# Attention output with V as the stationary tile, from fp32 products to three rounded ones

### Which function is being tuned?

```python
q = jnp.einsum('bxy,iyk->bxik', x, Wq).reshape(h, b, t, hs)
k = jnp.einsum('bxy,iyk->bxik', x, Wk).reshape(h, b, t, hs)
v = jnp.einsum('bxy,iyk->bxik', x, Wv).reshape(h, b, t, hs)
wei = jnp.einsum('hbqd,hbkd->hbqk', q, k) * hs ** (-0.5)
causal = jnp.tril(jnp.ones((t, t), dtype=bool))
wei = jnp.where(causal, wei, -jnp.inf)
wei = jax.nn.softmax(wei, axis=-1)
out = jnp.einsum('hbqk,hbkd->hbqd', wei, v)
out = out.reshape(b, t, h * hs)
out = out @ proj_w.T + proj_b
```

### Which lines change?

The probabilities are written in fp32, masked, copied to a rounded tile (ScalarE) and subtracted to a low tile (GpSimd). V is loaded for each group, split in the same manner (ScalarE, VectorE), and is the stationary tile of 65 columns; probabilities stream as the moving operand, in three products. The output comes as 65 x 512, with the denominators in its last row: ScalarE evacuates it to o_raw and den_row, the denominators go by DMA to 64 partitions, are inverted there by VectorE, and come back over DRAM as a broadcast to all partitions, to be multiplied by VectorE. The result is the transposed operand of the projection, so the eight transposes and the round trip of the output over DRAM are gone. Probability buffers go from four to two, and ticks are placed anew.

```diff
-SLOTS = 4
+SLOTS = 2
...
-    "trans_o": [9, 10], "proj_o": [10, 11], "trans_h2": [27],
-    "gate": [28, 29], "up": [28, 32], "trans_hq": [34, 43], "down": [38, 44],
...
+    "values": [3, 7, 7, 9, 11, 13, 16, 17, 19, 21, 23, 25, 27, 29, 31, 33, 35, 37, 41, 41],
+    "max1": [2, 3, 3, 4, 7, 9, 10, 12], "trans_max1": [16], "max0": [24, 25, 26, 27, 28, 31, 32, 34],
+    "trans_max0": [36], "proj": [1, 4, 10, 17, 22, 28], "trans_qk": [3, 8, 12, 19], "trans_h": [31],
+    "proj_o": [13, 16], "trans_h2": [27], "gate": [28, 29], "up": [28, 32], "trans_hq": [34, 42],
...
+    "p": [1, 3, 5, 7, 9, 11, 13, 15, 17, 19, 21, 23, 25, 27, 29, 31, 33, 35, 37, 39], "m1": [14], "m0": [36],
+    "tok": [0, 5, 10, 17, 24, 29], "qk": [2, 8, 12, 18], "h": [35], "o": [7, 21, 28, 41], "v": [38, 44],
+    "oT": [9, 13], "h2T": [25], "tanh": [27, 29], "hqT": [36, 41], "prepare": [0, 0, 9, 28, 49, 64, 79],
...
+    "max1": [0, 1, 2, 2, 6, 8, 11, 12], "max0": [20, 20, 22, 23, 28, 31, 32, 37], "v": [39, 47],
+    "invert": [24, 44], "normalize": [46, 50], "qk": [1, 8, 12, 18], "h": [37], "stats1": [18], "norm1": [25],
+    "oT": [11, 13], "residual": [13, 14], "norm2": [19], "quant_h2": [19, 19, 21, 21], "h2T": [23],
...
-POOL_AT = {"ln1": [29], "rs2": [5]}
+POOL_AT = {
+    "p": [1, 3, 5, 6, 9, 11, 13, 15, 17, 19, 21, 23, 25, 27, 29, 31, 33, 35, 39, 39], "ln1": [25, 25, 25],
+    "rs2": [18],
+}
 SP_AT = {
-    "x": [9], "dup": [17, 20], "v_store": [25, 28], "v_load": [32], "m1": [19], "m0": [34],
-    "o_store": [13, 21, 39, 40], "o_load": [2], "x_again": [9], "y": [47],
-    "prepare": [3, 4, 11, 11, 28, 45, 68],
+    "x": [12], "dup_q": [21, 41], "dup_k": [16], "v_store": [25, 28], "v_load": [29, 39], "m1": [13],
+    "m0": [33], "den": [10, 21, 28, 43], "r_store": [26, 45], "r_load": [26, 47], "x_again": [12], "y": [47],
...
+
+            def den_load(p, g, ch):
+
+                sp.wait_ge(oraw_ok, p.at(12, 6 * g + 3 * ch + 3))
+                sp.dma_start(den[HT * ch:HT * ch + HT, g, :],
+                             den_row[:, :].rearrange("o (n a) -> o n a", a=TA)).then_inc(den_in, 16)
+
+            def r_store(p, g):
+
+                sp.wait_ge(rden_ok, p.at(2, g + 1))
+                for ch in range(2):
+                    n = HT // 2
+                    sp.dma_start(r_scr[g][:, n * ch:n * ch + n].rearrange("i (t a) -> i t a", a=TA),
+                                 rden[HT * ch:HT * ch + HT, g, :]).then_inc(r_out, 16)
+
+            def r_load(p, g):
+
+                at0 = in_register(sp, p.at(64, 32 * g + 32))
+                at1 = in_register(sp, p.at(2, g))
+                sp.wait_ge(r_out, at0)
                 if positive(at1):
-                    sp.wait_ge(o_out[1], at1)
-                if positive(at2):
-                    sp.wait_ge(post, at2)
-                sp.dma_start(o_tok, o_scr[p.par]).then_inc(o_in, 16)
...
+            def lo_p(p, gr, u):
+                k = UNITS * gr + u
+                pool.wait_ge(phi_ok, p.at(20, k + 1))
+
+                if positive(p.at(20, k + 1 - SLOTS)):
+                    pool.wait_ge(pv_ok, p.at(20, k + 1 - SLOTS))
+                n = UCOLS[u]
+                g.tensor_tensor(p_lo[:, u % SLOTS, 0:n], probs[:, u % SLOTS, 0:n],
+                                p_hi[:, u % SLOTS, 0:n].bitcast(F32), ALU.subtract).then_inc(plo_ok, 1)
 
...
+            def hi_p(p, g, u):
+                k = UNITS * g + u
+                if u in DIAG:
+                    act.wait_ge(tri_ok, p.at(12, 6 * g + DIAG.index(u) + 1))
+                else:
+                    act.wait_ge(exp_ok, p.at(20, k + 1))
+
+                if positive(p.at(20, k + 1 - SLOTS)):
+                    act.wait_ge(pv_ok, p.at(20, k + 1 - SLOTS))
+                a.copy(p_hi[:, k % SLOTS, 0:UCOLS[u]], probs[:, k % SLOTS, 0:UCOLS[u]]).then_inc(phi_ok, 1)
...
+            def hi_v(p, g):
+                act.wait_ge(v_in[g], p.at(16, 16))
+
+                if positive(p.at(20, UNITS * (g + 1) - 20)):
+                    act.wait_ge(pv_ok, p.at(20, UNITS * (g + 1) - 20))
+                a.copy(v_hi[:, g, :, 0:D], v_pos[:, :, :]).then_inc(vhi_ok, 1)
+
+            def evac_o(p, g, ch):
+                act.wait_ge(pv_ok, p.at(20, UNITS * g + CHUNK_END[ch] + 1))
+
+                if positive(p.at(2, g - 1)):
+                    act.wait_ge(o_ok, p.at(2, g - 1))
+                if positive(p.at(64, 32 * g + 16 * ch)):
+                    act.wait_ge(den_in, p.at(64, 32 * g + 16 * ch))
+                n = HT // 2
+                src = po[0:D, :].rearrange("d (n j b) -> d b j n", j=H // 2, b=2)
+                for b in range(2):
+                    a.copy(o_raw[D * b:D * b + D, g, :, n * ch:n * ch + n], src[:, b, :, :]).then_inc(oraw_ok, 1)
+                a.copy(den_row[:, :].rearrange("o (i n) -> o i n", i=H),
+                       po[D:D + 1, :].rearrange("o (n i) -> o i n", i=H)).then_inc(oraw_ok, 1)
+
...
+            def invert(p, g):
+                dve.wait_ge(den_in, p.at(64, 32 * g + 32))
+
+                if positive(p.at(64, 32 * g - 32)):
+                    dve.wait_ge(r_out, p.at(64, 32 * g - 32))
+                v.reciprocal(rden[:, g, :], den[:, g, :]).then_inc(rden_ok, 1)
+
+            def normalize(p, g):
+                dve.wait_ge(r_in, p.at(64, 32 * g + 32))
+                dve.wait_ge(oraw_ok, p.at(12, 6 * g + 6))
+
+                if positive(p.at(2, 0)):
+                    dve.wait_ge(hqT_ok, p.at(2, 0))
+                to = o_tok[:, 0:HD].rearrange("p (j n) -> p j n", n=P)[:, :, HT * g:HT * g + HT]
+                v.tensor_tensor(to, o_raw[:, g, :, :], r_all[:, :, :], ALU.mult).then_inc(o_ok, 1)
 
             def lo_oT(p, u):
                 dve.wait_ge(oThi_ok, p.at(2, u + 1))
-                v.tensor_tensor(t_lo[:, :], pF[0][:, :], t_hi[:, :].bitcast(F32), ALU.subtract).then_inc(oTlo_ok, 1)
+                v.tensor_tensor(t_lo[:, :], o_tok[:, 512 * u:512 * u + 512], t_hi[:, :].bitcast(F32),
...
+            def lo_v(p, g):
+                dve.wait_ge(vhi_ok, p.at(2, g + 1))
+                v.tensor_tensor(v_lo[:, g, :, 0:D], v_pos[:, :, :], v_hi[:, g, :, 0:D].bitcast(F32),
+                                ALU.subtract).then_inc(vlo_ok, 1)
...
             def values(p, g, u):
                 k = UNITS * g + u
-                if k == 0:
-                    pe.wait_ge(v_in, p.at(32, 32))
+                if u == 0:
+                    pe.wait_ge(vlo_ok, p.at(2, g + 1))
                 if u in (0, 3):
 
-                    if positive(p.at(4, 2 * g + u // 3)):
-                        pe.wait_ge(o_ok, p.at(4, 2 * g + u // 3))
-                if u in DIAG:
-                    pe.wait_ge(tri_ok, p.at(12, 6 * g + DIAG.index(u) + 1))
-                else:
-                    pe.wait_ge(exp_ok, p.at(20, k + 1))
+                    if positive(p.at(12, 6 * g + u)):
+                        pe.wait_ge(oraw_ok, p.at(12, 6 * g + u))
+                pe.wait_ge(phi_ok, p.at(20, k + 1))
                 for kt, q0, n, o in UNIT[u]:
-                    for i in range(n // P):
-                        t = q0 // P + i
-                        last = mm(po[:, t % 4, :], probs[:, k % SLOTS, o + P * i:o + P * (i + 1)],
-                                  v_pos[:, p.par, g, kt, :], start=(u in (0, 3) and i == 0), stop=(kt == t),
-                                  skip_group_check=True)
+                    mm(po[0:D + 1, q0 % 512:q0 % 512 + n], v_hi[:, g, kt, :], p_hi[:, k % SLOTS, o:o + n],
+                       start=u in (0, 3), stop=False, skip_group_check=True)
+                    mm(po[0:D + 1, q0 % 512:q0 % 512 + n], v_lo[:, g, kt, :], p_hi[:, k % SLOTS, o:o + n],
+                       start=False, stop=False, skip_group_check=True)
+                pe.wait_ge(plo_ok, p.at(20, k + 1))
+                for kt, q0, n, o in UNIT[u]:
+                    last = mm(po[0:D + 1, q0 % 512:q0 % 512 + n], v_hi[:, g, kt, :], p_lo[:, k % SLOTS, o:o + n],
+                              start=False, stop=u in CHUNK_END, skip_group_check=True)
                 last.then_inc(pv_ok, 1)
-
...
-            def trans_o(p, u):
-                if u == 0:
-                    if isinstance(p.index(), int) and p.index() == 0:
-
-                        pe.wait_ge(prep_lo, split_count(len(CH)))
-                    pe.wait_ge(o_in, p.at(16, 16))
-
-                    if positive(p.at(2, 0)):
-                        pe.wait_ge(hqlo_ok, p.at(2, 0))
-                else:
-                    pe.wait_ge(oTlo_ok, p.at(2, 1))
-                for k in range(4):
-                    b = 4 * u + k
-                    last = tr(pF[0][:, k * P:(k + 1) * P], o_tok[:, b * P:(b + 1) * P], ident[:, :])
-                last.then_inc(oT_ok, 1)
 
```

More of the change, by code:

```diff
@@ L41 @@
 TA = P // H
-OOUT = 2 * 4 * 16
+HT = P // 2
 FH = [0, 3 * P, FF]
@@ L172, in adaln_block @@
     v_scr = nc.dram_tensor("v_scr", (2, P, HD), F32, kind="Internal").ap()
```

(126 more changed lines are left out.)

187 lines of the change are left out of this document (91 added, 96 removed), and 4 rows, old and new, of the table DVE_AT.

### What did one profiled run look like?

How to read it: one execution, slowest core, us unless ns; L and a number is a source line. 1 busy time by engine, 2 the same in 40 slices (tenths; PEclk the granted TensorE clock), 3 DMA queues, 4 the chain that set the end, 5 groups by cost and what they waited for, 6 DMA issues and landing times.

```text
span 1884.8 us, 38752 instructions
## 1 busy us (share of the span) xinstructions
PE 1755.5 (93%) x11902; PEld 1538.2 (82%) x11902; DVE 1381.9 (73%) x2871; ACT 737.8 (39%) x1430; POOL 271.9 (14%) x523
## 2 busy tenths in 40 slices
PE   2589999999999999999999999999999999999984
PEld 1378888888888888888888888888888888888873
DVE  4676777777777777777778777777777777778764
ACT  1233343444434344444344444443444444344420
POOL 0011111111111111111111111111111111111110
PEclk7688999999999999999999999999999999999996
DMA  6232332332323223332322332323223332322311
GB/s 146 59 76 76 87 85 58 82 90 76 86 79 92 60 73 89 81 81 79 92 75 60 89 89 77 83 82 88 65 72 89 81 81 78 93 79 56 82 42 32
DMA packets 199834, 147.95 MB, mean 78 GB/s; under 512 B 159992, under 2 KB 174328, under 8 KB 195640
## 3 DMA queue, kind: packets, MB, share of 16 engines
q1 hardware_dynamic: 199736, 147.00, 30.3%
HBM read 75.17 MB, written 37.95 MB: 60 GB/s over the span
## 4 chain that ended last, share of the span: by engine, by line
PE 74%; DMA 9%; DVE 8%; issue 5%; ACT 3%; SPq 1%; DVEq 0%; POOL 0%; ACTq 0%; POOLq 0%
PE po L1135 20%; PE mx L1098 8%; PE sT L1116 7%; DMA k_st<-k_st 7%; PE sT L1117 6%; PE pF L1052 6%; PE pF L1054 5%; PE pF L1053 5%; PE pS L1052 4%; PE pS L1077 3%; PE pS L1054 3%; PE pS L1053 3%; PE mx L1099 2%; PE pF L1153 1%; DVE m_col L864 1%
## 5 line engine op out<-in xcount | busy, mean ns | idle before, releaser
L1135 PEld LDWEIGHTS po<-area 128*128 128x128 f32 x4608 | 583.2, 193 | 19.9 <-POOL area L601 1.1
L1135 PE MATMUL po<-area 128*128 128x65 f32 x4608 | 592.9, 270 | 0.6 <-POOL area L601 0.5
L685 ACT ACTIVATE area<-sT 128x512 f32<-128x512 f32 (+1 forms) x640 | 355.4, 555 | 476.8 <-PE sT L1117 467.8
L864 DVE TENSOR_REDUCE m_col<-mx 128x1 f32<-128x128 f32 (+7 forms) x512 | 379.5, 754 | 214.4 <-PE mx L1099 197.3
L1116 PE MATMUL sT<-q_st,k_st 128*128 128x512 f32 (+3 forms) x768 | 314.3, 409 | 2.2 <-DMA q_mx<-m_rows 2.2
L601 POOL TENSOR_SCALAR_AFFINE_SELECT area<-area 128x128 f32<-128x128 f32 (+1 forms) x384 | 188.2, 497 | 810.3 <-ACT area L685 810.2
L1098 PE MATMUL mx<-k_st,q_st 128*128 128x512 f32 (+3 forms) x768 | 227.6, 363 | 31.8 <-DVE m_col L864 19.3
L1117 PE MATMUL sT<-q_mx,k_one 65*128 65x512 f32 (+3 forms) x768 | 255.4, 349 | 0.0
L670 ACT COPY tok<-pS 128x512 f32<-128x512 f32 x192 | 112.8, 587 | 239.2 <-PE pS L1054 239.2
L1098 PEld LDWEIGHTS mx<-k_st,q_st 128*128 128x128 f32 x768 | 142.4, 193 | 68.0 <-DVE m_col L864 29.3
L1052 PE MATMUL pS<-w_hi,h_hi 128*128 128x512 f32 x384 | 166.1, 433 | 16.1 <-DVE q_st L854 8.3
(11 more groups left out here) (137 smaller groups left out, 2703.9 us busy)
## 6 DMA issues: line engine op xcount, KB each, us to landing
q_mx<-q_st SPq DMA_DIRECT2D x32, 512.0 KB, 4.4
k_st<-k_st SPq DMA_DIRECT2D x32, 512.0 KB, 4.3
v_scr<-tok SPq DMA_DIRECT2D x64, 256.0 KB, 2.0
area<-v_scr SPq DMA_DIRECT2D x64, 256.0 KB, 3.3
o_scr<-o_pos SPq DMA_DIRECT2D x512, 32.0 KB, 1.9
area<-o_scr SPq DMA_DIRECT2D x32, 512.0 KB, 3.5
rows<-mod_scr SPq DMA_DIRECT2D x32, 512.0 KB, 4.6
rows<-mod_scr SPq DMA_DIRECT2D x32, 256.0 KB, 3.8
```

The costliest lines, as they stand in the source:

```text
L685: a.activation(probs[:, k % SLOTS, 0:UCOLS[u]], sT[:, k % 2, 0:UCOLS[u]], ACT.Exp, scale=SCALE).then_inc(exp_ok, 1)
L864: v.tensor_reduce(m_col[:, g, t:t + 1], src, AX.X, ALU.max, negate=True).then_inc(mxr_ok, 1)
L1135: last = mm(po[:, t % 4, :], probs[:, k % SLOTS, o + P * i:o + P * (i + 1)], v_pos[:, p.par, g, kt, :], start=(u in (0, 3) and i == 0), st ...
```

### How long did it take before?

| | before |
|---|---|
| time, median of 3 | 1882.05 us (1877.9 to 1885.91) |
| profiled execution: time, span | 1886.72 us, 1884.8 us |
| TensorE (PE) busy | 1755.5 us, 93% |
| VectorE (DVE) busy | 1381.9 us, 73% |
| ScalarE (ACT) busy | 737.8 us, 39% |
| GpSimd (POOL) busy | 271.9 us, 14% |
| PE busy from 200 to 1700 us | 1469.03 us, granted clock 1.00 |
| mean busy share of the DMA engines there | 0.31 |

### Did it help?

Slower: a run takes 11.8% more time than it did.

The changed kernel takes 2103.7 us (median; 2103.43 to 2107.36) against 1882.91 us before: a ratio of 1.118, interval 1.1153 to 1.1208. It is slower by 221 us.

A forecast was written before the change was run, and what follows sets the result against it. TensorE, busy for 93% of the span, was taken to bound the kernel. Saving 2.9 us a pair, 93 us, alone gives 1789 us; with 25 us charged for stalls, the forecast was 1812 us, range 1770 to 1900.

The forecast's parts named there:

- neither is full, but both run in order and wait on each other. I charge 25 us for stalls in all.: ScalarE and GpSimd in the new probability path: both have room, their waits on each other cost 25 us in all.
- GpSimd's 25 us a pair: Subtractions on GpSimd: work added per pair of 32, raising GpSimd to 34 of 54 us, not full.
- the 1789 us of the sum: Whole kernel: the time that TensorE's saving of 93 us alone gives, before the charge for stalls.
- The rival that it named: Mask, copy and subtraction late by 0.25 us in 640 units, 160 us, about 1950 us; 0.21 for slower overall.
- what TensorE saves shortens the span: TensorE, 93% busy, bounds the kernel: its saving shortens the span if the path from exponential to products keeps pace.
- A saving of 2.7 us a pair: TensorE's output products and eight transposes: forecast to save 2.9 us a pair, 93 us in all.
- The trip of the denominators: Denominators' trip after the output products: claimed off the path, with a dozen us free for it.
- Products of 512 columns: New output products on TensorE: 54 lots of 512 columns a pair at 0.235 us, 12.7 us in all.
- the subtraction at 1.33 us: Low part of the probabilities on GpSimd: about 1.4 us for 512 columns, from 0.74 us for 256.
- the copy at 0.58 us: Rounding copy of the probabilities on ScalarE: about 0.5 us in each of 20 units a pair.
- ScalarE at 763.91/1200 x 61.21 = 39 us a pair: ScalarE's load: gains some 14 us a pair, rising to about 37 of 54 us, not full.
- a unit's pitch at 1789 us: Spacing of the 20 units a pair: some 2.7 us, against 3.0 us and four handovers for the new chain.

### Why was the prediction wrong?

**The main cause.** The forecast was 1812 us, faster; measured was 2103.7 us against 1882.91. The cause is the subtraction that makes the low part of the probabilities: 640 instructions of 1.33 us (128x512) or 0.77 us (128x256) on GpSimd, during which VectorE's operations with two SBUF inputs, and one-input ones such as the integer mask of the quantization, are held. With each of them replaced by one-column operations of similar length, and every wait kept, the kernel took 1901.48 us: 202 of the 221 us. VectorE's busy time went from 1593.5 back to 1382.0 us, its old 1381.9. Up to 62 of the 202 us came by way of TensorE's clock, which was lower while it waited more (0.97 from 400 to 1600 us, 1.00 without the subtraction). The other 19 us are open.

**The step that failed first: "neither is full, but both run in order and wait on each other. I charge 25 us for stalls in all."** The prediction added GpSimd's 25 us a pair to GpSimd alone and left VectorE's durations as they were. A layer norm multiplication of 128x256 took 0.43 us without a subtraction beside it and 1.51 us when it started inside one; the VectorE time of a pair (one block of 128 tokens, of which there are 32) grew from 41.2 to 47.7 us and its length from 54.40 to 61.21 us. Beyond the 1789 us of the sum the kernel took 315 us, not 25. The stall is the wait of one instruction for the end of another on another engine, with no semaphore between them, so it stands in no list of waits and shows only as a longer duration. It could be seen before the change: in the old kernel the layer norm multiplication that starts beside a mask on GpSimd took 632 ns on average, the addition of the same size behind it 425.

The Trainium skill, SBUF — State Buffer, section Who interferes with whom, says that a VectorE instruction with two SBUF inputs contends with a GpSimd instruction that reads SBUF, that the 2-port modes do too, and that the later one is blocked for the whole of the earlier one. The traces agree for the subtraction: 1.51 us for 0.43 behind a 1.30 us subtraction, 1.57 for 1.30 us the other way round, 754 and 755 ns for maxima read from PSUM with and without it. They do not agree for operations of one column: with powers of 128x1 on GpSimd (0.58 and 0.63 us on average, SBUF inputs) in place of the subtractions, a multiplication of 128x512 with two SBUF inputs started inside one in 57 of 64 cases and took 0.69 us, no more than in the others. Here the measurement decides: the later instruction is not held for the whole of every earlier one.

**The rival that it named was the wrong one.** It feared the chain through mask, copy and subtraction, late by 0.25 us in each of 640 units, about 1950 us. With the subtraction done but TensorE never waiting for it the kernel took 2110.7 us: that wait cost nothing that can be measured. With the whole chain of waits kept and one-column operations in place of the subtractions it took 1901.48 us, so the chain itself did not make the loss.

**The second step that failed: "what TensorE saves shortens the span".** It rested on 93% busy and 1469.03 of 1500 us. But with a third of the output products left out of the kernel before, some 158 us of TensorE's work, and nothing else changed, it took 1885.29 us, a ratio of 1.0 (0.998 to 1.002). And without the subtraction the changed kernel took 1899.41 us, with TensorE at 1110.88/1200 x 54.63 = 50.6 us a pair instead of 1174.70/1200 x 54.40 = 53.3. A saving of 2.7 us a pair was there (2.9 were forecast) and went into waits. TensorE was nearly always busy, yet shorter work on it did not shorten a pair: with fewer products in the kernel before it waits for VectorE's maxima of the scores, 68.6 us in 1200 us instead of 11.6; in the changed kernel without the subtraction it waits 53.1 us for VectorE and 34.1 us for ScalarE. That the fixed order through VectorE holds the pair is read from these waits; no run shortened VectorE's work to test it. The chain of waits, 74% TensorE, did not show anything just behind TensorE. In the run with fewer products a part of the kept time is the clock, granted at 0.98 instead of 1.00, at most 2% or some 38 of the 158 us; in the changed kernel without the subtraction it was 1.00, and all of the saving went into waits. Which link of the fixed order sets the 54.4 us was not isolated. Nor was why the changed kernel without the subtraction stays 0.9% above before; removing ScalarE's 640 rounding copies gave 11 us (1888.82), a short copy of the denominators 9 us (1889.89), each alone and against a single execution of the kernel without either. The trip of the denominators, for which the prediction charged nothing, was not tested.

The Trainium skill, Perfetto Trace Analysis, section Identifying the Most-Contended Engine, says that matmul busy time is no good measure of how near TensorE is to its limit and names the share of the arithmetic's peak and weight-load busy time instead. By the second, TensorE had room: weight loads were busy for 1039.45 of 1200 us while matmuls showed 1174.70, and the run with fewer products bears out the caution, though a share of busy time of either kind would not have told how much was free.

**What held.** Products of 512 columns at 0.23 us (0.235 taken), 2.7 us saved by TensorE a pair, the subtraction at 1.33 us (1.4 taken), the copy at 0.58 us (0.5), ScalarE at 763.91/1200 x 61.21 = 39 us a pair (37). The prices were right; two engines' independence and the bound were assumed. Two small slips changed nothing: 1789 + 25 is 1814, not 1812, and a unit's pitch at 1789 us is 1789/640 = 2.8 us, not 2.7.

### What carries over to other kernels?

Before work goes to GpSimd, list what VectorE does at that time from SBUF: a wide subtraction or mask on GpSimd can hold VectorE's two-input operation until it ends, so price it on both engines. Operations of one column did not do so here. Compare mean durations of unchanged instructions in two profiles first; a stretch in them is a stall that no wait list shows. And before a change is priced by the work it takes from the busiest engine, take that much work out of the old kernel and look whether the time moves at all.

### What did the hardware show unexpectedly?

The granted clock of TensorE fell as it waited more: 1.00 from 400 to 1600 us before, 0.97 after the change, 1.00 again with the one-column operations. TensorE's share of busy time alone does not give it: the changed kernel had 83% and 0.949 over the whole run, the kernel before with subtractions added on GpSimd 84% and 0.847. TensorE's busy time in the whole run fell with it from 1735.3 to 1673.5 us for the same 9342 instructions, so up to 62 of the 202 us went through the slower clock; how much of that lay on the path was not isolated.
